# Quartered first loads and splits, and another order and owner for attention's constants, in a one-core transformer layer

### Which function is being tuned?

```python
qkv = x @ w_qkv                                  # (2, 1024, 512) @ (512, 1536)
q = q / sqrt(32)
scores = einsum('bqhd,bkhd->bhqk', q, k)
scores = where(causal_mask, scores, NEG)
out = einsum('bhqk,bkhd->bqhd', softmax(scores), v).reshape(b, s, 512) @ w_out
x = layernorm(x + out)
topv, idx = top 4 of 32 experts by sqrt(softplus(x @ router_w.T)) + bias, topv normalised
y = sum over the four of topv * (silu(clip(x @ wg.T)) * clip(x @ wu.T)) @ wd.T + the shared expert
out = layernorm(x + y)
```

### Which lines change?

In `project` the load of the q columns of the weights and all loads of x are cut into four transfers each, one for each slice of 128 rows, with a semaphore for each quarter; the splits of the weights go by quarters too, and TensorE waits for each quarter instead of the whole. In `attend` Pool makes mask and identities first, and TensorE waits only for these before the maxima. The constant rows of the key buffers and the buffers `rd` move from VectorE to Pool, behind the mask, and TensorE waits for them before the second product of scores. VectorE writes only its two small `mx2` buffers.

```diff
 # project, sync
-            for n in range(3):
+            def load_x(g, c):
+                sp.dma_start(x_raw[:, g, c], xT_v[:, c, g * G:(g + 1) * G]).then_inc(x_in[g % 2][c], 16)
+            for c in range(DC):
+                sp.dma_start(w_raw[:, c, 0:D], w_v[:, c, 0:D]).then_inc(w_first[c], 16)
+            for c in range(DC):
+                load_x(0, c)
+            for n in range(1, 3):
                 sp.dma_start(w_raw[:, :, n * D:(n + 1) * D], w_v[:, :, n * D:(n + 1) * D]).then_inc(w_in[n], 16)
-                if n != 1:
-                    s = n // 2
-                    sp.dma_start(x_raw[:, s], xT_v[:, :, s * G:(s + 1) * G]).then_inc(x_in[s], 16)
+            for c in range(DC):
+                load_x(1, c)
             for s in range(2):
-                sp.wait_ge(x_in[s], 16)
-                sp.dma_start(x_raw[:, 2 + s], xT_v[:, :, (2 + s) * G:(3 + s) * G]).then_inc(x_in[s], 16)
+                for c in range(DC):
+                    sp.wait_ge(x_in[s][c], 16)
+                    load_x(2 + s, c)
 # project, scalar
-            act.wait_ge(w_in[0], 16)
-            act.activation(w_hi[:, :, 0:D], w_raw[:, :, 0:D], ACT.Copy).then_inc(w_high, 1)
+            for c in range(DC):
+                act.wait_ge(w_first[c], 16)
+                act.activation(w_hi[:, c, 0:D], w_raw[:, c, 0:D], ACT.Copy).then_inc(w_high, 1)
...
-                    act.wait_ge(x_in[s], 16 * b + 16)
                     act.wait_ge(made, NO * (g + 1))
                     for c in range(DC):
+                        act.wait_ge(x_in[s][c], 16 * b + 16)
 # project, vector
-            dve.wait_ge(w_high, 1)
-            dve.tensor_tensor(w_lo[:, :, 0:D], w_raw[:, :, 0:D], f32(w_hi[:, :, 0:D]), ALU.subtract).then_inc(w_low, 1)
+            for c in range(DC):
+                dve.wait_ge(w_high, c + 1)
+                dve.tensor_tensor(w_lo[:, c, 0:D], w_raw[:, c, 0:D], f32(w_hi[:, c, 0:D]), ALU.subtract).then_inc(w_low, 1)
 # project, tensor
-            pe.wait_ge(w_low, 1)
...
                             if o == 0:
+                                pe.wait_ge(w_low, c + 1)
                                 pe.wait_ge(x_low, DC * g + c + 1)
 # attend, gpsimd
+            for one in (mask, ident_b, ident):
+                pool.memset(one[:], 0.0).then_inc(marks, 1)
+            pool.wait_ge(marks, 3)
+            pool.affine_select(out=mask[:], in_=mask[:], compare_op=ALU.is_ge, fill=NEG, base=0,
+                               pattern=[[-1, P]], channel_multiplier=1).then_inc(marks, 1)
+            for one in (ident_b, ident):
+                pool.affine_select(out=one[:], in_=one[:], compare_op=ALU.not_equal, fill=1.0, base=0,
+                                   pattern=[[-1, P]], channel_multiplier=1).then_inc(marks, 1)
+            pool.wait_ge(marks, 6)
+            for r in range(RING):
+                pool.memset(f32(ks[r][3 * HD:3 * HD + 1, :]), 1.0).then_inc(setup, 1)
+            pool.wait_ge(setup, RING)
+            for p in range(2):
+                pool.memset(vs[p][:, :, :, HD:], 1.0).then_inc(setup, 1)
             pool.memset(zeros[:], 0.0).then_inc(setup, 1)
...
             pool.memset(f32(kept.r_hi[:]), 0.0).then_inc(setup, 1)
             pool.memset(f32(kept.r_lo[:]), 0.0).then_inc(setup, 1)
...
+            pool.wait_ge(setup, RING + 5)
+            for g in range(2):
+                pool.memset(kept.rd[g][:], 1.0).then_inc(setup, 1)
+            pool.wait_ge(setup, SETUP)
 # attend, vector
-            dve.wait_ge(setup, 11)
-            for g in range(2):
-                dve.memset(kept.rd[g][:], 1.0).then_inc(setup, 1)
-            for r in range(RING):
-                dve.memset(f32(ks[r][3 * HD:3 * HD + 1, :]), 1.0).then_inc(setup, 1)
             for p in range(2):
-                dve.memset(mx2[p][:], NEG).then_inc(setup, 1)
-            dve.wait_ge(setup, SETUP)
+                dve.memset(mx2[p][:], NEG).then_inc(mx2_made, 1)
+            dve.wait_ge(mx2_made, 2)
 # attend, tensor
-            pe.wait_ge(setup, SETUP)
+            pe.wait_ge(marks, 6)
             for grp in range(LEAD):
...
+            pe.wait_ge(setup, SETUP)
             for c in range(LAST + 2):
```

More of the change, by code:

```diff
@@ L127, in project @@
         w_in = [m.sem(f"w_in{n}") for n in range(3)]
-        x_in = [m.sem(f"x_in{s}") for s in range(2)]
+        w_first = [m.sem(f"w_first_in{c}") for c in range(DC)]
+        x_in = [[m.sem(f"x_in{s}{c}") for c in range(DC)] for s in range(2)]
         w_high, w_low = m.sem("w_high"), m.sem("w_low")
@@ L326, in attend @@
         LAST = NC_ * NP2
-        SETUP = 11 + RING + 2 + 2
+        SETUP = RING + 7
         LIGHT, MID, HEAVY = (0, 1, 2, 3), (4, 5, 6, 7), (8, 9, 10, 11)
@@ L364, in attend @@
         w_raw = kept.stage[:].rearrange("p a t -> p (a t)").rearrange("p (c n) -> p c n", n=D)
-        setup = m_.sem("setup")
+        setup, marks, mx2_made = m_.sem("setup"), m_.sem("marks"), m_.sem("mx2_made")
         zeroed = [m_.sem(f"zeroed{p}") for p in range(2)]
@@ L436, in _ @@
         def _(pool):
+            for one in (mask, ident_b, ident):
[12 more added lines that the diff above has]
+                pool.memset(vs[p][:, :, :, HD:], 1.0).then_inc(setup, 1)
             pool.memset(zeros[:], 0.0).then_inc(setup, 1)
-            pool.memset(ident[:], 0.0).then_inc(setup, 1)
-            pool.memset(mask[:], 0.0).then_inc(setup, 1)
-            pool.memset(ident_b[:], 0.0).then_inc(setup, 1)
             pool.memset(f32(kept.r_hi[:]), 0.0).then_inc(setup, 1)
             pool.memset(f32(kept.r_lo[:]), 0.0).then_inc(setup, 1)
[L443 to L450, removed]
+            pool.wait_ge(setup, RING + 5)
+            for g in range(2):
+                pool.memset(kept.rd[g][:], 1.0).then_inc(setup, 1)
+            pool.wait_ge(setup, SETUP)
             def values(m):
```

### What does the profiler show before the change?

The page is one execution under the profiler, slowest core; times in us unless marked ns, Lnnn a source line. Parts: engine busy times, 40 slices in busy tenths (PEclk is TensorE's granted clock), DMA queues, the critical chain, the costliest instruction groups (busy, mean ns, idle before and its releaser), DMA issues. The chain is left out here.

```text
span 1271.2 us, 19742 instructions
## 1 busy us (share of the span) xinstructions
PE 1033.7 (81%) x5066; PEld 748.0 (59%) x5067; DVE 642.8 (51%) x1261; ACT 500.3 (39%) x934; POOL 534.8 (42%) x453
## 2 busy tenths in 40 slices
PE   6999779999999999899128959999999999996000
PEld 5777545555555555487117848877778778885000
DVE  3333375666656665077683414344444444444687
ACT  2121005454445454522302415556555555452111
POOL 4000103324333422441147784566575584432774
PEclk9999859999999998999558979999999999999555
DMA  8333472666656664440719876676675677433786
GB/s 316 117 115 116 149 182 77 170 165 169 171 155 170 180 175 128 114 150 1 277 35 375 311 304 221 210 262 249 244 255 206 241 262 256 157 111 113 232 297 221
DMA packets 105765, 243.36 MB, mean 191 GB/s; under 512 B 23792, under 2 KB 24048, under 8 KB 101488
## 3 DMA queue, kind: packets, MB, share of 16 engines
q1 hardware_dynamic: 89856, 157.29, 39.4%
q0 software_dynamic: 15856, 85.47, 19.1%
HBM read 140.59 MB, written 97.65 MB: 187 GB/s over the span
## 5 line engine op out<-in xcount | busy, mean ns | idle before, releaser
L1162 POOL TENSOR_TENSOR expert_w_lo<-w_raw,expert_w_hi 128x3072 fp32r<-128x3072 f32 x31 | 211.4, 6818 | 158.6 <-ACT expert_w_hi L1238 158.5
L566 DVE TENSOR_REDUCE mx<-ps_s 128x1 f32<-128x512 f32 (+3 forms) x384 | 197.2, 552 | 117.4 <-PE ps_s L589 90.1
L523 ACT ACTIVATE probs<-ps_st 128x512 f32<-128x512 f32 (+1 forms) x320 | 156.6, 551 | 178.8 <-PE ps_st L609 178.7
L464 POOL TENSOR_SCALAR_AFFINE_SELECT probs<-probs 128x256 f32<-128x256 f32 x128 | 51.0, 406 | 259.6 <-ACT probs L523 258.0
L105 PE MATMUL ps_gu<-expert_w_hi,xT_hi 128*128 (+1 forms) x384 | 153.1, 399 | 6.2 <-POOL expert_w_lo L1162 2.2
L589 PE MATMUL ps_s<-ks,qs 96*128 96x512 f32 (+3 forms) x384 | 143.4, 398 | 16.2 <-DVE mx L558 15.1
L1315 DVE TENSOR_SCALAR gu<-ps_gu 128x512 f32<-128x512 f32 x96 | 66.4, 691 | 175.8 <-PE ps_gu L105 175.8
L105 PE MATMUL ps_gu<-expert_w_hi,xT_lo 128*128 (+1 forms) x384 | 151.5, 395 | 0.0
L105 PE MATMUL ps_gu<-expert_w_lo,xT_hi 128*128 (+1 forms) x384 | 150.7, 392 | 0.0
L630 PE MATMUL ps_o<-probs,vs 128*64 128x512 f32 (+3 forms) x768 | 148.2, 508 | 0.0
L609 PE MATMUL ps_st<-qs,ks 97*128 97x512 f32 (+3 forms) x384 | 137.6, 396 | 1.3 <-ACT probs L523 1.3
(11 more groups left out here) (189 smaller groups left out, 1869.4 us busy)
## 6 DMA issues: line engine op xcount, KB each, us to landing
w_raw<-in_weights_dram POOLq DMA_DIRECT2D x30, 1536.0 KB, 7.0
xs<-zeros SPq DMA_DIRECT2D x32, 784.0 KB
xt<-xs SPq DMA_DIRECT2D x98, 256.0 KB, 2.8
ys<-y SPq DMA_DIRECT2D x96, 256.0 KB, 2.2
qs<-q_hi SPq DMA_DIRECT2D x64, 128.0 KB, 3.2
ks<-k_hi SPq DMA_DIRECT2D x64, 128.0 KB, 3.5
w_raw<-in_weights_dram SPq DMA_DIRECT2D x3, 1536.0 KB, 16.8
ys<-zeros_e POOLq DMA_DIRECT2D x9, 512.0 KB, 7.4
```

Of the source, the lines that this page charges most:

```text
L464: pool.affine_select(out=at, in_=at, compare_op=ALU.is_ge, fill=0.0, base=0, pattern=[[0, 2], [1, P]], channel_multiplier=-1).then_inc(mas ...
L523: act.activation(probs[x][k % 3][:, lo:lo + n], ps_st[u % 3][:, 0:n], ACT.Exp).then_inc(exp_done, 1)
L566: dve.tensor_reduce(out, ps_s[n % 3][:, 0:w], AX.X, ALU.max).then_inc(s_taken, 1)
L1162: pool.tensor_tensor(w_lo[:, slot[q]], w_raw[q % RAW][:], f32(w_hi[:, slot[q]]), ALU.subtract).then_inc(w_low, 1)
```

### How long did it take before?

| what | value |
|---|---|
| median of three executions | 1269.33 us (1268.83 to 1272.3) |
| the profiled execution, its own time | 1272.81 us |
| its span in the profile | 1271.2 us |
| TensorE matmul busy | 1033.7 us, 81% of the span |
| VectorE, ScalarE, Pool busy | 642.8, 500.3, 534.8 us |
| granted TensorE clock, mean | 0.906 of full speed |

### What happened to the run time?

Change in run time: -0.56%.

The changed kernel took 1264.57 us in the median of nine executions (1261.06 to 1267.93); the kernel before, measured beside it, 1272.3 us (1268.83 to 1276.21). The ratio is 0.9944, 95% interval 0.9926 to 0.9962: 7.1 us faster, between 4.8 and 9.4. Forecast were 10.7 us less and 1258.6 us, in a range of 1253 to 1265: the time lies just inside it, the gain is two thirds of the forecast one.

What follows compares the result with a forecast made beforehand. The prediction took the kernel to shorten by two stretches where TensorE idles, with the work outside them unchanged. Terms of -2.8 us (start of projection) and -7.9 us (start of attention) sum to -10.7 us, giving 1258.6 us, range 1253 to 1265.

Steps and rivals of the forecast that it cites:

- the wait before attention's maxima: Start of attention: TensorE starts at 156.9, when the first head's load lands, instead of 164.85; term -7.9 us.
- Pool's remaining constants: Start of attention: they take about 14 us, done near 167, long before TensorE has finished three heads of maxima.
- The failed step: Start of the projection: first x quarter lands at 7.2, TensorE starts at 8.6 instead of 11.40; term -2.8 us.
- a moment gained at the start is kept to the end of the projection: Projection: TensorE is busy without a gap between the two shortened stretches, so time gained at its start is kept.
- the assumption: Behind attention's start: the clock falls to half in either version and comes back the same time after the restart.
- the worry: Behind attention's start: TensorE stays at 1.2 GHz some 22 us longer, the gain is gone, about 1270 us.

### Why was the prediction wrong, and what of it was right?

**The main cause of the gain: the wait before attention's maxima.** Before the change TensorE stood idle for 15 us at the start of attention, until VectorE had written eight constant rows behind Pool's mask. The changed kernel lets the maxima begin when mask, identities and the first head are there, and has Pool write the rows meanwhile: 156.00 instead of 164.85. With this part of the change alone the kernel took 1261.71 us against 1271.22 (0.9924, 0.9905 to 0.9944), the full gain. With the whole change but the maxima waiting for all constants again, it took 1271.09 against 1270.73 (1.0003, 0.9987 to 1.0019), no gain. Both directions agree, so it is shown that the released wait carries the gain. Whether it would do so with the rows left on VectorE, which also reduces the maxima, was not run. The forecast named this part, put it at 7.9 us and the start at 156.9; with this part alone the trace shows 8.4 us and 156.4, and in the whole change 8.3 us without the projection's share. Pool's remaining constants, put at 14 us, took 10.7 (151.95 to 162.6), which cost nothing either way.

**The failed step: 2.8 us from quartered loads.** The prediction divided the time of a 1 MB load by four (0.7 us), had the first x quarter landed at 7.2, allowed 1.3 us for its two splits and had TensorE start at 8.6 instead of 11.40 (its own figures add up to 8.5). In the changed kernel the quarter was taken up at 8.80, its splits took 1.5 us, and TensorE started at 10.33. With the quarters alone the kernel took 1271.75 us against 1271.22 (1.0001, 0.9986 to 1.0015), so at most 1.8 us came from them. In the five traces with all quarters the first product started at 10.33, 11.40, 11.23, 10.07 and 11.05, and before at 11.40: the splits did overlap with the loads, but the bytes came later. Between 4 and 8 us the loads moved 402 GB/s as whole megabytes and 194 to 271 in quarters. Holding all later loads back did not help (the first x quarter was split at 9.70), and with the weights loaded whole the rate was 404 between 5 and 6 us and then, in the stretch of the x quarters, 172 and 342. So a quarter of a load is not a quarter of its time here. Why the rate falls stays open: the rows are of 2 KB in either form, no run tells the number of transfers from the order of their rows, and nothing was tried beyond these two runs of one execution each.

**Even what was gained at the start was cut down by the clock.** The prediction held that a moment gained at the start is kept to the end of the projection. In the changed kernel 1.07 us of earlier start became 0.53 us at the end of the projection, since the first products run at half rate (0.43 us apart) until the clock comes up, and that moment did not move with the start: fast products begin at 15.83 before and at 15.99 changed, 4.4 and 5.7 us after the first product. With the projection part alone it was 14.86, 3.5 us after it, and there the projection ended at the same 0.5 us earlier with no earlier start at all. In the five traces with all quarters it ended between 1.2 us earlier than before and at the same time. The Trainium skill, "TensorE: Matmul & The Clock Gate", Part 1, calls the transition variable from run to run, by half a microsecond to either side; these traces agree that it varies, and show more, 3.5 to 5.7 us.

**The clock behind attention's start: the assumption held, the worry didn't come true.** The prediction assumed that the clock returns as long after the restart as before. It rose 31.9 us after the first maxima before the change (in the first window below) and 34.0 us changed (between the other two). The columns are the busy us of PE, PEld, DVE, ACT and POOL, the granted clock, the DMA share and GB/s:

```profile
196.00:197.00 1.00, 1.00 (x4) 0.24 (x2) 0.35 (x1) 0.00 (x0) 0.00 (x0) 0.62 0.00 0
```

```profile
189.00:190.00 1.00, 1.00 (x4) 0.24 (x2) 0.00 (x0) 0.00 (x0) 0.00 (x0) 0.50 0.00 0
190.00:191.00 1.00, 1.00 (x6) 0.39 (x3) 0.00 (x0) 0.00 (x0) 0.00 (x0) 1.00 0.00 0
```

The split of w_out follows the first maxima by 45.4 and 46.8 us. That looks like 1.4 us given back, but the kernels with a late start and otherwise unchanged maxima had 46.7 (quarters alone) and 46.5 (maxima waiting for all), so the 45.4 of the profiled execution before was the odd one. The strongest way to the other side had been a half clock that lasts some 22 us longer after the earlier restart; it was in no trace. Nor is the pause alone what keeps the clock low: with TensorE kept busy through it the clock fell late in the first head of maxima and came back at about 192, and the time was that of the changed kernel (1263.83 us against 1271.22, 0.9943).

**The sum.** 10.7 forecast less 2.8 for the quarters leaves 7.9; what the quarters gave is too small to tell from nothing. Measured were 7.1 (4.8 to 9.4) for the whole change, 3.6 short of the forecast, of which the quarters' term is 2.8, and 9.6 (7.1 to 12.1) for the attention part alone. The absolute time missed by 6.0 us, of which 3.0 are the kernel before itself, 1272.3 us beside the changed one where three earlier executions gave 1269.33.

### What carries over to other kernels?

When an engine waits at the start of a stage for a list of constants, split the list by who needs which when: here one semaphore for the mask and one for the rest, needed 23 us later, were worth all of the gain, and with all of them still waited for, which engine writes them made no difference that could be measured. Whether the engine matters once the wait is split was not run; it was VectorE, which the first maxima need, that was freed here. Cutting a load in four so that work can start on the first part is worth what the first part's landing shows, not the division; read the transfer rate of that stretch in a trace before counting on it. Two profiled executions can differ by half as much again as the medians do, so a term read off a pair of traces is taken at the place where it arises, not at the end of the span.

### What did the runs show of the hardware?

- Four transfers of 256 KB in place of one of 1 MB, with the same 2 KB rows, at the start of the kernel: 194 to 271 GB/s between 4 and 8 us, where whole loads ran at 402.
- After a pause of 7 to 15 us the granted clock stayed at half for 32 to 35 us from the restart in all seven traces without the filler, though TensorE was busy 2.93 us or more in each full 4 us of it; before it rose, TensorE had been busy for 8 to 11 us almost without a gap. With the pause filled by products the clock stayed full and fell at about 165, 5.7 us into the maxima, after a window with TensorE busy 3.09 of 4 us.
- Pool wrote a 1 x 1024 row in 0.90 us (eight in 7.19), beside 0.91 us on VectorE, and back to back, where VectorE's began 1.07 us apart. Pool's writing beside the maxima did not slow them: the first head took 7.84 us with it (156.00 to 163.84) and 7.86 without (164.85 to 172.71).
